# Attention context with 32x64 tiles and 256 moving columns, and a new order of VectorE's work in a slot

## The edit

The context product takes 32x64 tiles of TensorE in place of 32x32: one matmul has the V of two heads stationary (64 columns) and moves the transposed probabilities of the same two heads, 256 columns for four query tiles. Half of what it writes belongs together, the other half (V of one head with probabilities of the other) is left unread. A burst has 256 matmuls instead of 512; a matmul moves twice as many columns. V is now projected as tokens by channels, 256 channels at a time, in two halves rather than four groups; it needs no turn, and is stored and read with other strides, without its bias, which is added to the context later. All V projections now fall in the first two groups. ScalarE copies the context out of PSUM in four pieces, VectorE scales it in place and ScalarE adds the V bias. In a slot VectorE now does addition with maximum, transpose, addition with maximum, transpose, where it did two of each in a row. The orders of the query tiles, the slots of the projections and the splitting of weights move with it.

```diff
-ORDER = ((0, 1, 2, 3), (3, 0, 1, 2), (2, 0, 1, 3), (2, 1, 0, 3))
-ROW_OF = ((0, 1, 2, 3), (0, 1, 3, 4), (0, 1, 2, 3), (2, 3, 4, 1))
+ORDER = ((0, 1, 2, 3), (3, 0, 1, 2), (0, 1, 2, 3), (2, 0, 1, 3))
+ROW_OF = ((0, 1, 2, 3), (1, 2, 3, 4), (0, 1, 2, 3), (2, 3, 4, 1))
...
-SLOT_PROJ = ([("v", 0, 0), ("v", 0, 1), ("q", 1, 0), ("k", 1, 0), ("k", 1, 1), ("v", 1, 0), ("v", 1, 1)]
-             + [x for a in (1, 2) for x in (("q", a + 1, 0), ("k", a + 1, 0), ("k", a + 1, 1), ("v", a + 1, 0), ("v", a + 1, 1))])
+SLOT_PROJ = ([("v", 0, c) for c in range(NT)] + [("q", 1, 0), ("k", 1, 0), ("k", 1, 1), ("v", 1, 0), ("v", 1, 1)]
+             + [("v", 1, 2), ("v", 1, 3), ("q", 2, 0), ("k", 2, 0), ("k", 2, 1)]
+             + [("q", 3, 0), ("k", 3, 0), ("k", 3, 1)])
 ALL_PROJ = START_PROJ + SLOT_PROJ
 
-MM_AT = {**{k: PROJ_MM for k in range(7)}, **{GSLOTS * a + i: 15 for a in (1, 2) for i in range(4, 8)}}
-
-BURST_AT = {1: (0, 12), 2: (12, 24), 3: (24, NB)}
-
-SPLIT_W_AT = {0: (3,), 1: (4,), 3: (5,), **{GSLOTS * a + i: (3 * a + 2 + i,) for a in (1, 2) for i in (1, 2, 3)}}
+MM_AT = {**{k: 14 for k in range(4)}, **{k: 13 for k in range(4, 8)}, **{k: 15 for k in range(12, 16)}, **{k: 9 for k in range(20, 24)}}
+
+BURST_AT = {1: (0, 11), 2: (11, 22), 3: (22, NB)}
+
+
+MATRICES = (("q", 0), ("k", 0), ("v", 0), ("q", 1), ("k", 1), ("v", 1), ("q", 2), ("k", 2), ("q", 3), ("k", 3))
+SPLIT_W_AT = {1: (3,), 2: (4,), 4: (5,), 9: (6,), 10: (7,), 17: (8,), 18: (9,)}
 MATRIX = {"q": 0, "k": 1, "v": 2}
...
-    vrep = put(at_vrep, "vrep", [P, GH, NB, DH])
-    vscr = [nc.dram_tensor(f"vscr{a}", [GH, DH, NB * DH], F32, kind="Internal").ap() for a in range(NG)]
+    w_of = [[put(at_wpart + (2 * m + p) * 2 * KB, f"wqk{m}_{p}", [P, KT, P], F32R) for p in range(2)] for m in range(2)]
+    w_of.append([put(at_wpart + (8 + 4 * p) * KB, f"wv{p}", [P, KT, HALF], F32R) for p in range(2)])
+    raw_of = [put(at_wraw + m * 2 * KB, f"wqk_raw{m}", [P, KT, P]) for m in range(2)] + [put(at_cn + 4 * KB, "wv_raw", [P, KT, HALF])]
+
+    vrep = put(at_vrep, "vrep", [P, NB, P])
+    vscr = nc.dram_tensor("vscr", [S, D], F32, kind="Internal").ap()
...
+    vout = [[put(at_pT + (16 * r + 12 + 2 * c) * KB, f"vout{r}_{c}", [P, 2, HALF]) for c in range(2)] for r in (4, 0)]
...
+    ps_all = nc.alloc_psum_tensor("ps_s", [P, GH, CH], F32)
+    ps_s = [ps_all[:, 2 * r:2 * r + 2, :].rearrange("p h x -> p (h x)") for r in range(2)]
...
-    def turned(a, tiles, j, b, quad):
+    def turned(a, tiles, pair, b, quad):
 
         parts, cols = slice(quad * DH, (quad + 1) * DH), slice(b * DH, (b + 1) * DH)
         rows = [ROW_OF[a][t] for t in tiles]
-        if rows == list(range(rows[0], rows[0] + len(rows))):
-            return pT[parts, rows[0]:rows[0] + len(rows), j, cols]
-        assert rows == [0, 1, 3, 4]
-        two = pT[parts, 0:2, j, cols]
-        across, (step, n), inner = two.ap
-        return bass.AP(tensor=two.tensor, offset=two.offset, ap=[list(across), [3 * step, 2], [step, n], list(inner)])
+        assert rows == list(range(rows[0], rows[0] + len(rows)))
+        return pT[parts, rows[0]:rows[0] + len(rows), 2 * pair:2 * pair + 2, cols]
...
-            def store_v(a):
-                sp.wait_ge(vT_done, NC * (a + 1))
-                sp.dma_start(vscr[a].rearrange("j i x -> (j i) x"), vturn[a // (NG - 1)][:].rearrange("p c x -> p (c x)")).then_inc(v_stored, 16)
+            def store_v(h, c):
+                sp.wait_ge(proj_full, ALL_PROJ.index(("v", h, c)) + 1)
+                sp.dma_start(vscr[c * 2 * P:(c + 1) * 2 * P, h * HALF:(h + 1) * HALF].rearrange("(t p) x -> p t x", p=P),
+                             vout[h * c // 2][c % 2][:]).then_inc(v_stored[h][c % 2], 16)
 
             def load_v(a):
-                sp.wait_ge(v_stored, 16 * (a + 1))
-                if a:
-                    sp.wait_ge(pv_done, a)
+                for r in range(2):
+                    sp.wait_ge(v_stored[a // 2][r], 16 * 2)
+                wait_if(sp, pv_done, a)
                 for quad in range(GH):
-                    sp.dma_start(vrep[quad * DH:(quad + 1) * DH].rearrange("i j b d -> i j (b d)"),
-                                 vscr[a].rearrange("j i x -> i j x")).then_inc(vrep_loaded, 16)
+                    sp.dma_start(vrep[quad * DH:(quad + 1) * DH], vscr[:, a * P:(a + 1) * P].rearrange("(b i) x -> i b x", i=DH)
+                                 ).then_inc(vrep_loaded, 16)
...
+                    if what == "v":
+
+                        for i in (2 * m, 2 * m + 1):
+                            two, (kt, w, y) = i // len(todo), todo[i % len(todo)]
+                            tile = (2 * c + two) % GH
+                            mm = pe.matmul(out[:, two * HALF:(two + 1) * HALF], xT[c // 2][y][:, kt, tile * P:(tile + 1) * P],
+                                           w_of[x][w][:, kt, :], start=(i % len(todo) == 0), stop=(i % len(todo) == len(todo) - 1))
+                        continue
...
-                cols = slice(tiles[0] * DH, (tiles[-1] + 1) * DH)
+
+
                 for b in range(lo, hi):
-                    for j in range(GH):
+                    for pair in range(2):
+                        parts = slice(2 * pair * DH, 2 * (pair + 1) * DH)
                         for quad in range(GH):
-                            out = ps_b[j * DH:(j + 1) * DH, quad, cols] if n < NG else bank[quad][j * DH:(j + 1) * DH, 0:DH]
-                            mm = pe.matmul(out, vrep[quad * DH:(quad + 1) * DH, j, b, :],
-                                           turned(a, tiles, j, b, quad), start=(b == 0), stop=(b == NB - 1))
+                            out = (ps_b if n < NG else ps_all)[parts, quad, 0:2 * DH * len(tiles)]
+                            mm = pe.matmul(out, vrep[quad * DH:(quad + 1) * DH, b, parts],
+                                           turned(a, tiles, pair, b, quad), start=(b == 0), stop=(b == NB - 1))
...
-            def finish_context(n):
+            def scale_context(n):
                 a, tiles = PARTS[n]
                 t0, nt = tiles[0], len(tiles)
-                dve.wait_ge(pv_done, n + 1)
-                dve.wait_ge(rbT_out, n + 1)
-                if a == 1:
-                    dve.wait_ge(v_stored, 16 * (NG - 1))
-                if a == NG - 1:
-                    dve.wait_ge(vT_done, NC * NG)
-                if n < NG:
-                    dve.tensor_tensor(cn[:, a, t0 * P:(t0 + nt) * P].rearrange("p (t q d) -> p q t d", t=nt, d=DH),
-                                      ps_b[:, :, t0 * DH:(t0 + nt) * DH].rearrange("p q (t d) -> p q t d", d=DH),
-                                      rbT[:, t0:t0 + nt, :].rearrange("p t (q d) -> p q t d", d=DH), ALU.mult).then_inc(cn_done, 1)
-                    return
-                for two in range(2):
-                    cols = slice((2 * t0 + two) * 2 * DH, (2 * t0 + two + 1) * 2 * DH)
-                    last = dve.tensor_tensor(cn[:, a, cols].rearrange("p (q d) -> p q d", d=DH),
-                                             ps_s[two][:].rearrange("p (q x) -> p q x", q=2)[:, :, 0:DH],
-                                             rbT[:, t0, two * 2 * DH:(two + 1) * 2 * DH].rearrange("p (q d) -> p q d", d=DH), ALU.mult)
-                last.then_inc(cn_done, 1)
+                if n == NG:
+                    dve.wait_ge(pv_done, n + 1)
+                    dve.wait_ge(rbT_out, n + 1)
+                    for j in range(GH):
+                        parts = slice(j * DH, (j + 1) * DH)
+                        last = dve.tensor_tensor(cn[parts, a, t0 * P:(t0 + nt) * P].rearrange("p (q x) -> p q x", x=DH),
+                                                 ps_all[parts, :, j % 2 * DH:(j % 2 + 1) * DH],
+                                                 rbT[parts, t0, :].rearrange("p (q x) -> p q x", x=DH), ALU.mult)
+                else:
+                    dve.wait_ge(ctx_out, n + 1)
+                    cols = cn[:, a, t0 * P:(t0 + nt) * P]
+                    last = dve.tensor_tensor(cols, cols, rbT[:, t0:t0 + nt, :].rearrange("p t x -> p (t x)"), ALU.mult)
+                last.then_inc(cn_scaled, 1)
...
-            turns_of_v = {1: (0,), 2: (1,), 6: (2,), 7: (3,), 15: (4,), 16: (5,), 23: (6,), 24: (7,)}
             for k in range(SLOTS):
                 a, i = divmod(k, GSLOTS)
                 if a and i == 0:
@@ -834,21 +844,20 @@
                 if k == SLOTS - 2:
                     inverse(NG - 1)
                 softmax_in(2 * k)
+                if k:
+                    turn(2 * k - 2)
                 softmax_in(2 * k + 1)
                 if a and i == 3:
-                    finish_context(a - 1)
+                    scale_context(a - 1)
                 if k:
-                    turn(2 * k - 2)
                     turn(2 * k - 1)
-                for v in turns_of_v.get(k, ()):
-                    turn_v(v)
...
+            def context_out(n):
+
+                a, tiles = PARTS[n]
+                t0, nt = tiles[0], len(tiles)
```

(134 more changed lines are left out.)

## The computation

```python
q = (x @ Wq + bq).reshape(B, S, N_HEAD, HEAD_DIM).transpose(0, 2, 1, 3)
k = (x @ Wk + bk).reshape(B, S, N_HEAD, HEAD_DIM).transpose(0, 2, 1, 3)
v = (x @ Wv + bv).reshape(B, S, N_HEAD, HEAD_DIM).transpose(0, 2, 1, 3)
scores = jnp.einsum('bhqd,bhkd->bhqk', q / math.sqrt(HEAD_DIM), k)
scores = scores + attention_bias
scores = jnp.where(src_mask, -jnp.inf, scores.astype(jnp.float32))
probs = jax.nn.softmax(scores, axis=-1).astype(v.dtype)
ctx = jnp.einsum('bhqk,bhkd->bhqd', probs, v)
ctx = ctx.transpose(0, 2, 1, 3).reshape(B, S, D)
x = x + (ctx @ Wo + bo)
h = _ln(x) * g2 + beta2
ff = _gelu2(h @ W1 + b1) @ W2 + b2
```

## The kernel as it stood

| What | Value |
|---|---|
| time, median of 2 runs | 498.94 us (496.84 to 501.05) |
| the profiled execution's own time | 498.04 us |
| its span, slowest core (core 7) | 496.2 us |
| spans of the 8 cores | 479.4 to 496.2 us |
| TensorE busy, matmuls | 332.9 us (67%) |
| VectorE busy | 266.4 us (54%) |
| ScalarE busy | 187.5 us (38%) |
| GpSimd busy | 174.4 us (35%) |
| DMA, mean rate | 129 GB/s, 63.83 MB |

### One profiled run, no edit

The page is one execution under the profiler, slowest core; times in us unless marked ns, Lnnn a source line. Parts: engine busy times, 40 slices in busy tenths (PEclk is TensorE's granted clock), DMA queues, the critical chain, the costliest instruction groups (busy, mean ns, idle before and its releaser), DMA issues.

```text
span 496.2 us, 13813 instructions; the slowest of 8 cores (479.4 to 496.2 us)
## 1 busy us (share of the span) xinstructions
PE 332.9 (67%) x6283; PEld 238.0 (48%) x6283; DVE 266.4 (54%) x410; ACT 187.5 (38%) x302; POOL 174.4 (35%) x98
## 2 busy tenths in 40 slices
PE   6875885166688175788264744544446999999994
PEld 5553552044455043455132430443445898767783
DVE  6474798673276672267760369531003644555557
ACT  3347896152147241147230235301003444534440
POOL 0171895861471851463963303630003310000000
PEclk9778999566899666899665775797558899999998
DMA  7991389961349851339665229500002002222212
GB/s 192 323 298 37 116 220 233 305 188 46 108 111 204 301 180 57 110 102 256 237 208 136 89 62 206 160 5 4 4 7 83 1 1 85 85 87 85 86 42 85
DMA packets 33162, 63.83 MB, mean 129 GB/s; under 512 B 2640, under 2 KB 17488, under 8 KB 33104
## 3 DMA queue, kind: packets, MB, share of 16 engines
q1 hardware_dynamic: 33104, 62.95, 44.1%
HBM read 59.79 MB, written 3.15 MB: 127 GB/s over the span
## 4 chain that ended last, share of the span: by engine, by line
PE 34%; DMA 22%; issue 18%; DVE 15%; ACT 4%; POOL 3%; SPq 3%; DVEq 0%; ACTq 0%; POOLq 0%
PE ps_b L491 15%; DMA row<-in_bias 9%; DMA w_raw<-in_W 5%; DVE pT L741 4%; PE ps_b L595 4%; DMA vrep<-vscr 3%; PE ps_s L586 3%; POOL row L408 3%; PE ps_b L507 3%; PE ps_s L464 3%; PE ps_s L491 3%; DVE row L732 2%; DMA ada<-in_W_ada 2%; PE ps_b L439 2%; ACT w_part L1018 2%
## 5 line engine op out<-in xcount | busy, mean ns | idle before, releaser
L408 POOL TENSOR_TENSOR row<-row,maskneg 128x1024 f32<-128x1024 f32 x64 | 134.8, 2135 | 78.5 <-DMA row<-in_bias 78.3
L732 DVE CUSTOM_DVE_ANT_0 row<-ps_s,row 128x1024 f32<-128x1024 f32 x64 | 75.7, 1211 | 98.3 <-PE ps_s L464 69.1
L1024 ACT ACTIVATE row<-row,negmax 128x1024 f32<-128x1024 f32 x64 | 73.4, 1148 | 137.8 <-DVE negmax L732 137.6
L491 PE MATMUL ps_b<-pT,vrep 32*32 32x128 f32 (+1 forms) x4096 | 72.9, 327 | 54.2 <-issue 51.1
L491 PEld LDWEIGHTS ps_b<-pT,vrep 32*32 32x32 f32 x4096 | 57.9, 117 | 78.4 <-issue 68.4
L464 PE MATMUL ps_s<-kpair,qpair 32*128 32x512 f32 x256 | 51.5, 836 | 46.6 <-DVE negmax L732 42.1
L741 DVE STREAM_TRANSPOSE pT<-row 128x1024 f32<-128x1024 f32 x64 | 75.6, 1220 | 0.0
L586 PE MATMUL ps_s<-hT,w_part 128*128 128x512 f32 (+1 forms) x240 | 47.5, 350 | 0.9 <-DVE w_part L792 0.9
L595 PE MATMUL ps_b<-w_part,u 128*128 128x512 f32 x192 | 46.6, 393 | 1.8 <-DVE u L888 1.7
L392 POOL TENSOR_TENSOR wqkv<-wqkv_raw,wqkv 128x512 fp32r<-128x512 f32 x12 | 15.5, 1289 | 83.3 <-ACT wqkv L936 83.3
L464 PEld LDWEIGHTS ps_s<-kpair,qpair 32*128 32x128 f32 x256 | 13.8, 233 | 63.1 <-issue 32.6
(11 more groups left out here) (113 smaller groups left out, 334.1 us busy)
## 6 DMA issues: line engine op xcount, KB each, us to landing
row<-in_bias SPq DMA_DIRECT2D x64, 512.0 KB, 8.0
vrep<-vscr SPq DMA_DIRECT2D x16, 512.0 KB, 11.7
w_raw<-in_W SPq DMA_DIRECT2D x32, 256.0 KB, 3.1
xin<-in_x SPq DMA_DIRECT2D x4, 512.0 KB, 10.1
ada<-in_W_ada SPq DMA_DIRECT2D x4, 512.0 KB, 11.1
vscr<-vturn SPq DMA_DIRECT2D x3, 512.0 KB, 7.1
wqkv_raw<-in_Wq SPq DMA_DIRECT2D x4, 256.0 KB, 13.6
wqkv_raw<-in_Wk SPq DMA_DIRECT2D x4, 256.0 KB, 6.8
```

The lines of the kernel that those rows point to most:

```text
L408: pool.tensor_tensor(row[s % RING][:], row[s % RING][:], maskneg[:, t, :], ALU.add).then_inc(mask_added, 1)
L491: mm = pe.matmul(out, vrep[quad * DH:(quad + 1) * DH, j, b, :], turned(a, tiles, j, b, quad), start=(b == 0), stop=(b == NB - 1))
L732: dve.tensor_tensor_reduce(row[s % RING][:], ps_s[s % 2][:], row[s % RING][:], -1.0, 3.0e38, ALU.add, ALU.min, negmax_at(s)).then_inc(max_ ...
L1024: act.activation(row[s % RING][:], row[s % RING][:], ACT.Exp, scale=-1.0, bias=negmax_at(s), accum_out=sums_at(s)).then_inc(exp_done, 1)
```

## On the chip

Run time went down by 12.6%.

The kernel with the change takes 435.84 us (median of 2 runs, 435.79 to 435.89) against 498.94 us: a ratio of 0.8735, with a 95% interval of 0.8577 to 0.8894. In some executions the cores of one die run longer at a lower granted clock; the ratios leave such executions out, and where a run was profiled in one, its lines and stretches are from the other die.

The account below looks back on a forecast made before the run. The prediction took the context product, bound by its rate of issue rather than columns, to set the pace in four stretches. 498.9 - 25 (tail) - 18 (middle) - 2 (V turns) + 5 (projections) + 3 (V pieces) gave about 462 us, range 444 to 484.

Parts of the forecast that it names:

- The side: Whole kernel: faster by over 2% at chance 0.88, within 2% 0.08, slower 0.04.
- the main cause: Context product: rate of issue binds, not columns, at 26 and 30 ns a record; the change halves the records.
- The end of the attention: Last two parts, running alone: 1,024 records instead of 2,048, 29 us instead of 57, counted as 25 us off.
- The context product between the scores: Bursts in three groups: about 10 us off each, counted as 6 us each for waits behind them, 18 us in all.
- the 30 us counted: Three bursts between the scores: about 10 us off each, before allowing for the transfers behind them.
- the cut of 12 us: Behind the three bursts: bias or V waits of 16 to 17 us don't shrink, so 6 us counted instead of 10.
- Two readings of the forecast: From the profile before: transfers of 16 to 17 us after each burst, and a burst stretch ending at 216.5 us.
- the 4 us each that the forecast took off: Stretches behind the three bursts: gain per group lowered from about 10 to 6 us for transfers that don't shrink.
- The V path and the projections: VectorE's V turns 2 us off; projections in the first group 5 us on; V read in 512-byte pieces 3 us on.
- These side terms: Outside bursts and tail: 2 us off for V turns, 5 us on for projections, 3 us on for V pieces.
- The way to a slower kernel: Middle: tiles overlap four deep, 100 ns a record, V pieces slow every transfer, kernel 515 us; chance of slower 0.04.
- The 26 to 52 ns that the forecast counted with: Bursts in the middle: 52 ns a record at a low clock, half at the full one; 512 records need 14 to 27 us.

## Review

### Why the prediction was wrong, and what was right in it

The side was right, and the main cause is the one named: the context product was bound by the number of its matmuls, not by their columns, and the change halves that number. With the small tiles put back alone the kernel took 497.5 us (one run), against 435.8 us with the large ones and 498.9 us before. With small tiles and half of the matmuls left out it took 425.9 us, so it is the number and not the width of the tile. The tiles are worth 62 us, as much as the whole change. Of the rest of the change one part gains some 7 us and another, VectorE's order, loses 5 us with the small tiles and 9 to 12 us with the large ones.

**The end of the attention.** The forecast took 25 us off the two parts that run alone, 57 us before. They take 31.9 us, 25.3 us less. This step held. With half of the columns in each matmul they take 2.3 us less, so the columns cost little there, and the forecast had left room for that.

**The context product between the scores.** This is the step that failed. For groups 0 to 2 the context product runs as a burst between the scores of the next group. The forecast had 10 us off each of the three bursts and then cut that to 6 us, since a transfer of 16 to 17 us stood on the chain of waits behind each burst and would not shrink: 18 us in all. From the start of one burst to the next the kernel gained 9.9, 13.4 and 8.7 us, 32.0 us in all. Between the kernels that differ in the tiles alone, the bursts are 11.9, 10.7 and 12.5 us shorter, 35.1 us instead of the 30 us counted. Of these 35.1 us, 33.3 us arrive, since the stretches from the end of a burst to the start of the next stay nearly as they were: 38.6, 38.6 and 28.6 us with the small tiles, 40.3, 38.8 and 28.5 us with the large ones. So the cut of 12 us was the larger error: what a burst gains is not lost behind it. (Two readings of the forecast were off by a little: the transfers were 16.4, 14.8 and 16.8 us, and the second burst ended at 214.7 us and not at 216.5 us.)

The transfers were no fixed cost of the stretch either. In the kernel after, no transfer of bias or V stands on the chain between the bursts, and the stretches are no shorter than with the small tiles, or than before the change. With the V load moved one slot earlier, transfers of 9.1 us come back onto the chain, and the kernel takes 434.6 us, no more. Transfers as long as the 16 us of the kernel before were not put back.

The whole change did lengthen the stretches behind the bursts, by 2.0, 2.3 and 6.6 us against the kernel before, close to the 4 us each that the forecast took off. That is a coincidence. VectorE's order adds 3 to 5 us to each stretch, and the shorter bursts add 1.8 us in all three; what lengthens the third further is not shown. The rest of the change made the bursts some 8 us shorter besides, which was not forecast either.

**VectorE's order.** The forecast gave the alternation no term. It costs some 9 to 12 us: with the old order put back the kernel took 426.6 us against 435.8 us. The scores of the next slot wait for both maxima, and the transpose between them lengthens a slot from 4.55 to 4.99 us between two bursts, which is some 2 to 3 us of each of the three stretches; the rest of the loss is not traced. The change is faster in spite of this part.

**The V path and the projections.** The forecast had 2 us off for VectorE's turns of V, 5 us on for the projections put into the first group, and 3 us on for V read in pieces of 512 bytes: 6 us slower. Instead the way to the first burst became 3.8 us shorter, and the median transfer of `vrep` took 10.6 us instead of 11.7 us. With both the tiles and the order as they were, what is left of the change took 0.987 of the time before, some 7 us less. Neither cost shows; which part brings the 7 us was not tried. These side terms are the other part of the error: 14 us of the 26 us lie between the bursts, and 11 us in the way to the first burst and behind the attention.

**The way to a slower kernel** was that 32x64 tiles overlap only four deep, at 100 ns a record. The measured rate is 28 to 34 ns in the last parts, and 35 to 46 ns in the pieces of the bursts (160 records in 5.53 us, 166 in 7.59 us). The 26 to 52 ns that the forecast counted with for the bursts hold.

### What to carry to other kernels

When many small matmuls run at one time per record whatever their columns, count matmuls: here a wider tile that computes twice what is needed and throws half away was worth 62 us of 499, since it halved the number. The columns are the next limit: with half of them in the wide tiles the kernel took 427.5 us, 8 us less. What a shortened stretch gains must not be written off against a transfer that the chain shows elsewhere: compare the length of the stretch behind it, and see what fills it. In a loop between two engines, look for what the other engine waits for (here the second maximum), and put nothing ahead of it that can run later.

### What the runs showed of the hardware that was not expected

The context product had a beat. TensorE in order of time in the kernel before, in the first of the last two parts (start, length, what, and in brackets the idle time ahead of it):

```profile
322.00 1.69 PE L491 MATMUL ps_b<-pT,vrep 32*32 32x96 f32 x128 [1.77 <-issue]
325.45 1.69 PE L491 MATMUL ps_b<-pT,vrep 32*32 32x96 f32 x128 [1.76 <-issue]
328.91 1.69 PE L491 MATMUL ps_b<-pT,vrep 32*32 32x96 f32 x128 [1.76 <-issue]
```

And in the kernel after, in the last part:

```profile
301.27 2.26 PE L512 MATMUL ps_s<-pT,vrep 32*64 32x64 f32 x128 [1.51 <-issue]
305.27 2.26 PE L512 MATMUL ps_s<-pT,vrep 32*64 32x64 f32 x128 [1.74 <-issue]
```

These are 128 matmul records, with as many weight loads, and then 1.5 to 1.8 us of nothing: 3.45 us a beat before, 4.00 us after. Within a beat a record takes 13 ns (1.69 us by 128), half of the 27 ns that the whole comes to. The part of the kernel after that moves 192 columns has no such pauses: 370 records run in 10.43 us, 28 ns each, so there the columns fill the time that was idle. The queue that brings instructions moved 49 packets of 16 KB before (0.80 MB) and 30 after, 19 fewer, and while the last parts of the kernel before ran, 15 of them passed, about one a beat (in the first part they start at 319.6, 323.0, 326.5 and 329.9 us). The page's count of instructions fell by 4,923 (13,813 to 8,890), which is 19.2 times 256. The beat depends little on the clock: from 316 to 340 us the granted clock of the kernel before was 0.97, nearly all at its upper level of 2.4 GHz, and the first of the two parts took 26.1 us; with the small tiles put back alone it was 0.50, the lower level of 1.2 GHz, and the same part took 28.2 us. So it reads as if TensorE waited for the next block of its own instructions, and the tiles gained because there were fewer instructions to bring. That the blocks are what it waits for is read from the beat and the packets; no run varied the blocks alone.

The Trainium skill, in "Runtime: NRT & Kernel Launch", section "Instruction fetch mechanics", has instructions come in blocks of 16 KiB, 256 at a time, which is the beat's 128 matmuls and 128 loads; it calls the cost of crossing into a block mostly hidden, and here, if that is the cause, it was half of the time. The Trainium skill, in "TensorE: Matmul & The Clock Gate", section "Wait — 56ns, not 53.3ns?", has a floor of about 25 ns from one matmul's start to the next. The mean of 27 ns for a record would fit it, but the 13 ns within a beat do not, and the measurement decides. Counted by the program's matmuls, of two records each, it is 26 ns within a beat and 54 ns on average. In either count the pauses double the time, so a floor for each matmul is not what binds here.
